# Weaving the value matmuls of an attention block between TensorE's other matmuls

## What was changed

Every function of TensorE's stream becomes a generator that yields after each matmul. `tick` issues what was due in one tick, in the order of before, without the values. `step` chains the two ticks of a slot to one stream, and `weave` issues that stream with the values of the unit before: seven matmuls of the stream, then one tile of values after each further matmul (the seventh's included), and at the end what is left of the tiles. The semaphore waits stay with the first matmul of their function and the increments with the last. The other engines' code is not touched.

```diff
             def three(dst, stat, mov, first, final):
                 mm(dst, stat[0], mov[0], start=first, stop=False)
+                yield
                 mm(dst, stat[0], mov[1], start=False, stop=False)
+                yield
                 return mm(dst, stat[1], mov[0], start=False, stop=final)
...
             def values(p, g, u):
...
                         last = mm(po[:, t % 4, :], probs[:, k % SLOTS, o + P * i:o + P * (i + 1)],
                                   v_pos[:, p.par, g, kt, :], start=(u in (0, 3) and i == 0), stop=(kt == t),
                                   skip_group_check=True)
-                last.then_inc(pv_ok, 1)
+                        if o + P * (i + 1) == UCOLS[u]:
+                            last.then_inc(pv_ok, 1)
+                        yield
...
+            def tick(p, s, att, nxt, nxt2, last, tail, prep):
...
+                if att:
+                    if s % 2 == 0:
+                        yield from scores(p, s // 2 // UNITS, s // 2 % UNITS)
+                    for t in due(PE_AT, "max1", s):
+                        yield from max_scores(p, 1, t)
...
+            def weave(main, fill):
+
+                for n, _ in enumerate(main):
+                    if n >= 6:
+                        next(fill, None)
+                for _ in fill:
+                    pass
+
+            def both(first, second):
+                yield from first
+                yield from second
 
             def step(p, att=True, nxt=True, nxt2=True, last=True, tail=True, prep=None):
-                for s in range(TICKS):
...
-                    if s == 1:
-                        if last:
-                            values(p + -1, 1, UNITS - 1)
-                    elif att and s % 2 == 1:
-                        values(p, (s - 3) // 2 // UNITS, (s - 3) // 2 % UNITS)
+                for s in range(0, TICKS, 2):
+                    main = both(tick(p, s, att, nxt, nxt2, last, tail, prep),
+                                tick(p, s + 1, att, nxt, nxt2, last, tail, prep))
+                    if s == 0:
+                        weave(main, values(p + -1, 1, UNITS - 1) if last else iter(()))
+                    else:
+                        weave(main, values(p, (s - 2) // 2 // UNITS, (s - 2) // 2 % UNITS) if att else iter(()))
```

More of the change, by code:

```diff
@@ L1045, in trans_h @@
                     pe.wait_ge(tok_ok, p.at(QKV, 0))
-                for e in range(EC):
-                    last = tr(pS[:, e * P:(e + 1) * P], xs[:, p.par, e * P:(e + 1) * P], ident[:, :])
-                last.then_inc(hT_ok, 1)
+                tr(pS[:, 0:P], xs[:, p.par, 0:P], ident[:, :])
+                yield
+                tr(pS[:, P:2 * P], xs[:, p.par, P:2 * P], ident[:, :]).then_inc(hT_ok, 1)
+                yield
             def three(dst, stat, mov, first, final):
                 mm(dst, stat[0], mov[0], start=first, stop=False)
+                yield
                 mm(dst, stat[0], mov[1], start=False, stop=False)
+                yield
                 return mm(dst, stat[1], mov[0], start=False, stop=final)
@@ L1067, in project @@
                 for e in range(EC):
-                    last = three(pS[:, :], (h_hi[:, e, :], h_lo[:, e, :]),
-                                 (w_hi[:, u // 2, e, cols], w_lo[:, u // 2, e, cols]), e == 0, e == EC - 1)
-                last.then_inc(qkv_ok, 1)
+                    last = yield from three(pS[:, :], (h_hi[:, e, :], h_lo[:, e, :]),
+                                            (w_hi[:, u // 2, e, cols], w_lo[:, u // 2, e, cols]), e == 0, e == EC - 1)
+                    if e == EC - 1:
+                        last.then_inc(qkv_ok, 1)
+                    yield
             def trans_qk(p, u):
@@ L1077, in trans_qk @@
                     last = tr(pS[:, j * P:(j + 1) * P], tok[:, j * P:(j + 1) * P], ident[:, :])
-                last.then_inc(qk_ok, 1)
+                    if j == 3:
+                        last.then_inc(qk_ok, 1)
+                    yield
             def max_scores(p, g, t):
@@ L1098, in max_scores @@
                     mm(mx[:, c0 + a:c0 + b], q, k_st[:, p.par, HD * g + a:HD * g + b], start=True, stop=True)
+                    if b < n:
+                        yield
                 mm(mx[:, c0 + n - P:c0 + n], mask_b[:, :], ident_b[:, :], start=False, stop=True,
                    skip_group_check=True).then_inc(mx_ok, 1)
+                yield
             def trans_max(p, g):
@@ L1116, in scores @@
                     mm(sT[:, k % 2, o:o + n], k_st[:, p.par, ks], q_st[:, p.par, qs], start=True, stop=False)
+                    yield
                     last = mm(sT[:, k % 2, o:o + n], k_one[:, p.par, ks], q_mx[:, p.par, qs], start=False, stop=True)
-                last.then_inc(st_ok, 1)
+                    if o + n == UCOLS[u]:
+                        last.then_inc(st_ok, 1)
+                    yield
             def values(p, g, u):
@@ L1153, in trans_o @@
                     last = tr(pF[0][:, k * P:(k + 1) * P], o_tok[:, b * P:(b + 1) * P], ident[:, :])
-                last.then_inc(oT_ok, 1)
+                    if k == 3:
+                        last.then_inc(oT_ok, 1)
+                    yield
             def project_o(p, u):
@@ L1163, in project_o @@
                     b = 4 * u + k
-                    last = three(pF[1][:, 0:E], (t_hi[:, k * P:(k + 1) * P], t_lo[:, k * P:(k + 1) * P]),
-                                 (pw_hi[:, b, :], pw_lo[:, b, :]), b == 0, b == KB - 1)
-                last.then_inc(proj_ok, 1)
+                    last = yield from three(pF[1][:, 0:E], (t_hi[:, k * P:(k + 1) * P], t_lo[:, k * P:(k + 1) * P]),
+                                            (pw_hi[:, b, :], pw_lo[:, b, :]), b == 0, b == KB - 1)
+                    if k == 3:
+                        last.then_inc(proj_ok, 1)
+                    yield
             def trans_h2(p):
@@ L1171, in trans_h2 @@
                     last = tr(pF[0][:, e * P:(e + 1) * P], o_tok[:, 3 * E + e * P:3 * E + (e + 1) * P], ident[:, :])
-                last.then_inc(h2T_ok, 1)
+                    if e == EC - 1:
+                        last.then_inc(h2T_ok, 1)
+                    yield
             def gate_up(p, z, w):
@@ L1183, in gate_up @@
                     cols = slice(FF * w + FH[z], FF * w + FH[z + 1])
-                    last = three(pF[w][:, 0:n], (t_hi[:, e * P:(e + 1) * P], t_lo[:, e * P:(e + 1) * P]),
-                                 (gu_hi[:, e, cols], gu_lo[:, e, cols]), e == 0, e == EC - 1)
-                last.then_inc(gu_ok, 1)
+                    last = yield from three(pF[w][:, 0:n], (t_hi[:, e * P:(e + 1) * P], t_lo[:, e * P:(e + 1) * P]),
+                                            (gu_hi[:, e, cols], gu_lo[:, e, cols]), e == 0, e == EC - 1)
+                    if e == EC - 1:
+                        last.then_inc(gu_ok, 1)
+                    yield
             def trans_hq(p, u):
@@ L1199, in trans_hq @@
                     last = tr(pF[0][0:m, k * P:(k + 1) * P], hq[:, b * P:b * P + m], ident[:, :])
-                last.then_inc(hqT_ok, 1)
+                    if k == 2:
+                        last.then_inc(hqT_ok, 1)
+                    yield
             def down(p, u):
@@ L1209, in down @@
                     m = P if b < FB - 1 else FLAST
-                    last = three(pF[1][:, 0:E], (t_hi[0:m, k * P:(k + 1) * P], t_lo[0:m, k * P:(k + 1) * P]),
-                                 (wd_hi[0:m, b, :], wd_lo[0:m, b, :]), b == 0, b == FB - 1)
-                last.then_inc(down_ok, 1)
+                    last = yield from three(pF[1][:, 0:E], (t_hi[0:m, k * P:(k + 1) * P], t_lo[0:m, k * P:(k + 1) * P]),
+                                            (wd_hi[0:m, b, :], wd_lo[0:m, b, :]), b == 0, b == FB - 1)
@@ L1214, in behind @@
+                    if k == 2:
+                        last.then_inc(down_ok, 1)
+                    yield
             def behind(p, s):
                 for i in due(PE_AT, "trans_o", s):
-                    trans_o(p, i)
+                    yield from trans_o(p, i)
                 for i in due(PE_AT, "proj_o", s):
-                    project_o(p, i)
+                    yield from project_o(p, i)
                 for i in due(PE_AT, "trans_h2", s):
-                    trans_h2(p)
+                    yield from trans_h2(p)
@@ L1221, in behind @@
                 for i in due(PE_AT, "gate", s):
-                    gate_up(p, i, 0)
+                    yield from gate_up(p, i, 0)
                 for i in due(PE_AT, "up", s):
-                    gate_up(p, i, 1)
+                    yield from gate_up(p, i, 1)
                 for i in due(PE_AT, "trans_hq", s):
-                    trans_hq(p, i)
+                    yield from trans_hq(p, i)
                 for i in due(PE_AT, "down", s):
-                    down(p, i)
-            def step(p, att=True, nxt=True, nxt2=True, last=True, tail=True, prep=None):
-                for s in range(TICKS):
```

(35 more changed lines are left out.)

## The program it belongs to

```python
mod = (silu(c) @ wmod).reshape(4, 6, 1, -1)          # sa, ca, ga, sb, cb, gb
h = layernorm(x) * (1 + ca) + sa
q, k, v = (einsum('bxy,iyk->bxik', h, W).reshape(16, 4, 1024, 64) for W in (Wq, Wk, Wv))
wei = softmax(where(causal, q @ k.T * 64 ** -0.5, -inf))
x = x + ga * ((wei @ v).reshape(4, 1024, 1024) @ proj_w.T + proj_b)
h = layernorm(x) * (1 + cb) + sb
hid = silu(fp4_linear(h, w_gate)) * fp4_linear(h, w_up)   # fp4_linear quantizes both operands
x = x + gb * fp4_linear(hid, w_down)
```

## The kernel as it stood

| | |
|---|---|
| median of 3 runs | 1886.21 us (1885.55 to 1892.81) |
| the profiled execution | 1886.72 us, span 1884.8 us |
| TensorE matmuls (PE) | 1755.5 us busy, 93%, 11902 instructions |
| TensorE weight loads (PEld) | 1538.2 us, 82% |
| VectorE (DVE) | 1381.9 us, 73% |
| ScalarE (ACT) | 737.8 us, 39% |
| GpSimd (POOL) | 271.9 us, 14% |
| matmuls of `values` (line 1135) | 4608 instructions, 592.9 us, 270 ns each |
| `mx` matmuls' waits for VectorE (line 1098, PE and PEld) | 19.3 + 29.3 us |
| mean granted TensorE clock | 0.97 |

### Profiler output for the unedited kernel

How to read it: one execution, slowest core, us unless ns; L and a number is a source line. 1 busy time by engine, 2 the same in 40 slices (tenths; PEclk the granted TensorE clock), 3 DMA queues, 4 the chain that set the end, 5 groups by cost and what they waited for, 6 DMA issues and landing times.

```text
span 1884.8 us, 38752 instructions
## 1 busy us (share of the span) xinstructions
PE 1755.5 (93%) x11902; PEld 1538.2 (82%) x11902; DVE 1381.9 (73%) x2871; ACT 737.8 (39%) x1430; POOL 271.9 (14%) x523
## 2 busy tenths in 40 slices
PE   2589999999999999999999999999999999999984
PEld 1378888888888888888888888888888888888873
DVE  4676777777777777777778777777777777778764
ACT  1233343444434344444344444443444444344420
POOL 0011111111111111111111111111111111111110
PEclk7688999999999999999999999999999999999996
DMA  6232332332323223332322332323223332322311
GB/s 146 59 76 76 87 85 58 82 90 76 86 79 92 60 73 89 81 81 79 92 75 60 89 89 77 83 82 88 65 72 89 81 81 78 93 79 56 82 42 32
DMA packets 199834, 147.95 MB, mean 78 GB/s; under 512 B 159992, under 2 KB 174328, under 8 KB 195640
## 3 DMA queue, kind: packets, MB, share of 16 engines
q1 hardware_dynamic: 199736, 147.00, 30.3%
HBM read 75.17 MB, written 37.95 MB: 60 GB/s over the span
## 4 chain that ended last, share of the span: by engine, by line
PE 74%; DMA 9%; DVE 8%; issue 5%; ACT 3%; SPq 1%; DVEq 0%; POOL 0%; ACTq 0%; POOLq 0%
PE po L1135 20%; PE mx L1098 8%; PE sT L1116 7%; DMA k_st<-k_st 7%; PE sT L1117 6%; PE pF L1052 6%; PE pF L1054 5%; PE pF L1053 5%; PE pS L1052 4%; PE pS L1077 3%; PE pS L1054 3%; PE pS L1053 3%; PE mx L1099 2%; PE pF L1153 1%; DVE m_col L864 1%
## 5 line engine op out<-in xcount | busy, mean ns | idle before, releaser
L1135 PEld LDWEIGHTS po<-area 128*128 128x128 f32 x4608 | 583.2, 193 | 19.9 <-POOL area L601 1.1
L1135 PE MATMUL po<-area 128*128 128x65 f32 x4608 | 592.9, 270 | 0.6 <-POOL area L601 0.5
L685 ACT ACTIVATE area<-sT 128x512 f32<-128x512 f32 (+1 forms) x640 | 355.4, 555 | 476.8 <-PE sT L1117 467.8
L864 DVE TENSOR_REDUCE m_col<-mx 128x1 f32<-128x128 f32 (+7 forms) x512 | 379.5, 754 | 214.4 <-PE mx L1099 197.3
L1116 PE MATMUL sT<-q_st,k_st 128*128 128x512 f32 (+3 forms) x768 | 314.3, 409 | 2.2 <-DMA q_mx<-m_rows 2.2
L601 POOL TENSOR_SCALAR_AFFINE_SELECT area<-area 128x128 f32<-128x128 f32 (+1 forms) x384 | 188.2, 497 | 810.3 <-ACT area L685 810.2
L1098 PE MATMUL mx<-k_st,q_st 128*128 128x512 f32 (+3 forms) x768 | 227.6, 363 | 31.8 <-DVE m_col L864 19.3
L1117 PE MATMUL sT<-q_mx,k_one 65*128 65x512 f32 (+3 forms) x768 | 255.4, 349 | 0.0
L670 ACT COPY tok<-pS 128x512 f32<-128x512 f32 x192 | 112.8, 587 | 239.2 <-PE pS L1054 239.2
L1098 PEld LDWEIGHTS mx<-k_st,q_st 128*128 128x128 f32 x768 | 142.4, 193 | 68.0 <-DVE m_col L864 29.3
L1052 PE MATMUL pS<-w_hi,h_hi 128*128 128x512 f32 x384 | 166.1, 433 | 16.1 <-DVE q_st L854 8.3
(11 more groups left out here) (137 smaller groups left out, 2703.9 us busy)
## 6 DMA issues: line engine op xcount, KB each, us to landing
q_mx<-q_st SPq DMA_DIRECT2D x32, 512.0 KB, 4.4
k_st<-k_st SPq DMA_DIRECT2D x32, 512.0 KB, 4.3
v_scr<-tok SPq DMA_DIRECT2D x64, 256.0 KB, 2.0
area<-v_scr SPq DMA_DIRECT2D x64, 256.0 KB, 3.3
o_scr<-o_pos SPq DMA_DIRECT2D x512, 32.0 KB, 1.9
area<-o_scr SPq DMA_DIRECT2D x32, 512.0 KB, 3.5
rows<-mod_scr SPq DMA_DIRECT2D x32, 512.0 KB, 4.6
rows<-mod_scr SPq DMA_DIRECT2D x32, 256.0 KB, 3.8
```

The lines of the kernel that those rows point to most:

```text
L685: a.activation(probs[:, k % SLOTS, 0:UCOLS[u]], sT[:, k % 2, 0:UCOLS[u]], ACT.Exp, scale=SCALE).then_inc(exp_ok, 1)
L864: v.tensor_reduce(m_col[:, g, t:t + 1], src, AX.X, ALU.max, negate=True).then_inc(mxr_ok, 1)
L1135: last = mm(po[:, t % 4, :], probs[:, k % SLOTS, o + P * i:o + P * (i + 1)], v_pos[:, p.par, g, kt, :], start=(u in (0, 3) and i == 0), st ...
```

## On the chip

The edit cost 6.2% of the run time.

The kernel became slower: 2004.84 us against 1885.88 us in the same session, a ratio of 1.0622 (95% interval 1.0603 to 1.0641). That is 119 us, or some 4 us in each of the 32 steps. One detail of the change: the count of seven goes by yields, and the mask matmul of a score maximum has none ahead of it, so that it is not counted.

What follows compares the result with a forecast made beforehand. TensorE was taken as the bound, 1755.5 of 1884.8 us busy. Throughput at about 0, waits of 10 to 25 and 5 to 10 us, less 10 to 20 us returned, summed to about +7 us: 1893 us, range 1860 to 1918.

Steps and rivals of the forecast that it cites:

- Throughput: Value tiles woven between long matmuls on TensorE: as many weight loads stand behind short matmuls as before, gain about 0.
- The alternative: Value loads hide fully under long neighbours, saving 0.1 us for perhaps a fifth of 2304 tiles; with maxima's waits, 1830 us.
- Values that wait for the normalize: Values opening a new accumulation wait 0.3 to 0.4 us, at one to two places in each of 32 pairs: 10 to 25 us.
- Cover: Transposes of the attention output lose the values as cover after them, which may add 5 to 10 us.
- The credit of 10 to 20 us for the score maxima: Spreading the main matmuls may return 10 to 20 of the 48.6 us of waits for score maxima held by VectorE.

## Afterwards

### Why the prediction was wrong

**The main cause.** The change moved each slot's value tiles from the slot's end to a place after its seventh matmul. TensorE, which was nearly always busy, then met results of other engines that were not ready, and everything behind such a matmul stopped with it. With the values of 7 of the 20 slots of a step (1, 2, 4, 6, 8, 14 and 19, counted from 0) put back to the slot's end, the kernel took 1894.66 us: 110 of the 119 us lost were back. That undid 24 of the 36 places of a step where a tile had come to stand between two main matmuls. Alternating tiles with long matmuls costs nearly nothing by itself: in that run a slot with four woven tiles took 6.90 us, against 6.86 us with the burst.

The Trainium skill says in "TensorE: Matmul & The Clock Gate", section "Step-by-step: what each phase is for", that matmuls stay in program order and only weight loads are pulled ahead. The trace agrees: with a value tile held to 1056.21 us by its mask, the 512-column matmul behind it, which waits for nothing, started at 1056.45 us.

The mean step of the changed kernel is 4.06 us longer (58.48 against 54.42 us, over 22 steps in the middle; the first and last steps lost less). By the lengths of its slots, 1.33 us of that lie in two slots whose values wait for the mask (8 and 19), 1.37 us in three that lost cover (5, 7 and 9), 0.61 us in two whose values wait for the normalize (4 and 14), 0.60 us in slot 16 and 0.44 us in slot 2; the other eleven are together 0.29 us shorter. The causes are read from the trace: in each of the 22 steps the matmul that is late there starts 0.05 to 0.06 us after the result that it needs (0.13 us after the normalize), where 0.2 us or more lay between in the kernel before. Slot 2 has no such wait. A run with that one wait removed exists only for the mask in slot 8.

**Throughput, forecast as unchanged: right, but for one place.** A 320-column matmul and a tile take 0.37 us woven; apart they took 0.15 us and 0.20 to 0.23 us. The alternative, that loads would hide and bring the time to 1830 us, did not happen. The exception is slot 2, where a tile came between matmuls whose weights have 64 rows: that costs 0.33 us of the slot's 0.44 us (the last section), over 32 steps some 11 us.

**Values that wait for the normalize, forecast at 10 to 25 us: right.** There are two such places in a step, as forecast. The one in slot 14, rows from the timelines of PE and DVE of the changed kernel, put in order of time:

```profile
1069.16 0.34 PE L1055 MATMUL pF<-gu_lo,t_hi 128*128 128x384 f32 x1
1069.27 0.42 DVE L873 TENSOR_TENSOR o_pos<-po,rden 128x256 f32<-128x256 f32 x1
1069.33 0.34 PE L1057 MATMUL pF<-gu_hi,t_lo 128*128 128x384 f32 x1
1069.83 0.43 PE L1149 MATMUL po<-area 128*128 128x65 f32 x2 [0.15 <-DVE o_pos L873]
```

The normalize ends at 1069.69 us. The tile starts 0.50 us after the gate matmul ahead of it, where two gate matmuls lie 0.17 us apart, so it is 0.33 us late, where 0.3 to 0.4 us were forecast. In slot 4 the loss is 0.12 us (2.78 against 2.66 us). By these lengths 32 steps lose some 14 us. The list of waits has only 4.0 us in 25 waits, as it counts only what lies behind the modelled end of the matmul before: 0.15 of the 0.33 us here.

**Values that wait for the mask: this wait was not in the sum at all.** The forecast looked at the normalize alone, but the values of a diagonal unit also need GpSimd's mask. The list shows 20.4 us of waits for it at the matmuls and 43.2 us at their weight loads, much of it the same time. In slot 8 the first tile started 1.00 us after the matmul ahead of it, 0.23 us without the wait; in slot 19 it was 0.40 against 0.12 us. That makes an estimated 34 us over 32 steps. With GpSimd's power for the second norm moved behind the mask of unit 7, and nothing else, the kernel took 1980.16 us, 25 us less than the changed one, and slot 8 had its old length. GpSimd is busy for 14% of the span, but works in order, and had stood for 19 us at that power.

**Cover, forecast at 5 to 10 us for the transposes of the attention output: the right mechanism, mis-sized, and only one of its places.** The burst at a slot's end gave ScalarE and VectorE some 0.8 us to finish before TensorE asked for the result. In slot 5, where the second four of these transposes are, the loss was 7.56 - 6.86 = 0.70 us, over 32 steps 22 us; it fell to 0.05 us when the slot before got its burst back. The same loss showed in two slots that the forecast did not list: in slot 9 (0.43 us; the list of waits has the token copy of ScalarE, 2.6 before, 9.3 us after) and in slot 7 (0.24 us), where the transpose of the score maxima waits for VectorE. The three make 1.37 us a step, some 44 us over 32 steps.

**Main matmuls that the tiles delay: not in the sum either.** Slot 16 is 0.60 us longer. In slot 14 the tiles stand between the gate matmuls, so ScalarE's output of the gate is later, VectorE waits for it, and the score maxima behind it in VectorE's order release TensorE later. VectorE's wait for ScalarE's output had risen from 14.8 to 46.8 us, in this row of the list of waits of the changed kernel. It was 14.7 us again, and slot 16 took 2.76 us, with the values of slots 2, 4, 8, 14 and 19 put back.

```profile
DVE area L926 <- ACT hq L706: 46.8, 32, 2.9
```

**The credit of 10 to 20 us for the score maxima: this step failed outright.** The list had 19.3 us at the matmuls and 29.3 us at the weight loads before; after it has 27.9 and 50.9 us, and with the values of those five slots put back 18.8 and 28.8 us. The 48.6 us that the credit was taken from counted the same time twice: in the trace before, the two together cover 29.4 us. The change made these waits longer, as in slot 16, and returned none of them. My reading of why, without a run for it alone: the first seven matmuls of a slot, where most maxima stand, follow each other as closely as before, and the values that used to stand between the maxima of two slots are gone from there.

In all: the forecast priced two kinds of waits at 10 to 25 and 5 to 10 us and set a credit of 10 to 20 us against them (the middles make +10 us, the text says +7). The first was right. The second came to 44 us, the credit to nothing, and the waits for the mask (34 us) and in slot 16 (19 us) had no term. That the sum pointed to the slower side is luck, not insight: without the credit, which did not come, it would have been 15 to 35 us, still far from 119.

**What stays open.** The last 9 us: slots 7 and 8 still have 0.19 and 0.18 us too much with the seven slots put back, and no run took these apart. The trace points to slot 5, whose tiles were still woven in that run: its burst used to follow the projection of the attention output, and VectorE's last operation of the residual, which needs that projection, now starts 1.12 us into slot 6, where it started at 0.31 us. The maxima's transpose in slot 7 and, by VectorE's variance and GpSimd's power, the mask in slot 8 come behind it. No run put slot 5 back alone. And with its values at the end, slot 2 is still 0.34 us longer while slot 1 is woven; this wait was gone with the values of slot 1 put back.

### What to carry to other kernels

A busy engine whose order was tuned has cover in it: work that looks misplaced at the end of a stage is often what the other engines need to finish. Before moving such work, list for each piece both what it waits for (with the slowest engine in that chain, and what stands ahead of it in that engine's own order) and what used to wait behind it; check each place against its own slot, and do not take one place for all. Moving one entry of another engine's order can be worth more than its busy share suggests, as 25 us for one GpSimd instruction shows. And read a short wait from the start of the matmul and the end of what it needs, not from the list of waits alone: the list had 4.0 us where the slots had lost some 14 us.

### What the runs showed of the hardware

The weights of the last block of the down projection have 64 rows, not 128. The tiles woven around its matmuls, in the timeline of PEld of the changed kernel:

```profile
918.39 0.31 PEld L1149 LDWEIGHTS po<-area 128*128 128x128 f32 x2
...
918.74 0.31 PEld L1149 LDWEIGHTS po<-area 128*128 128x128 f32 x2
919.11 0.18 PEld L1053 LDWEIGHTS pF<-wd_hi,t_hi 64*128 64x128 f32 x1
919.42 0.30 PEld L1149 LDWEIGHTS po<-area 128*128 128x128 f32 x2
```

Between weights of 128 rows a tile's loads start 918.74 - 918.39 = 0.35 us after those of the tile before; across one 64-row matmul it is 919.42 - 918.74 = 0.68 us, for the same two value instructions and 256 columns. A switch between 64 and 128 rows of weights, there and back, cost 0.33 us here. The rows are of slot 2, which was 0.44 us longer in the changed kernel and in which TensorE has no wait in the trace, so most of that slot's loss is this switch.

And in the run with all tiles of a slot in one burst after its seventh matmul the granted clock fell to the lower of its two levels (1.2 instead of 2.4 GHz) for short stretches: it was 0.50 from 495 to 512 us and 0.86 on the mean of 476 to 536 us, where the changed kernel kept 1.00. The rows show TensorE waiting 0.84 and 0.44 us in the 4 us before its bursts went from 1.00 to 1.81 us.
